# Expert weight preparation and list scatters rearranged over the tiles of an attention stage

**Profiler page.** One profiled execution on the slowest core, in us unless ns is written; L12 is line 12 of the kernel. 1 busy time (PEld: TensorE's weight loads), 2 busy tenths in 40 slices (PEclk: granted clock), 3 DMA queues, 4 the chain that ended last, 5 costly groups with the idle time before them and its releaser, 6 DMA issues. The chain is left out here.

```text
span 1787.2 us, 32027 instructions
## 1 busy us (share of the span) xinstructions
PE 1453.6 (81%) x9221; PEld 887.5 (50%) x9285; DVE 1056.0 (59%) x2000; ACT 667.7 (37%) x1141; POOL 545.0 (30%) x568
## 2 busy tenths in 40 slices
PE   0998494948668695950599999999999998999998
PEld 0444252524334352530366666666666664777666
DVE  5675483938456575865244444444444444899999
ACT  1443252524233342530244444444444443444443
POOL 2103131221313131314121212121212211888886
PEclk9999696988789796985799999999999999999999
DMA  2324132232313242410244343434344343688886
GB/s 99 100 66 66 36 84 34 73 50 70 60 47 65 53 76 36 92 20 0 80 115 112 112 116 107 117 106 117 108 115 109 114 114 104 219 259 256 259 260 228
DMA packets 115022, 190.05 MB, mean 106 GB/s; under 512 B 35280, under 2 KB 43472, under 8 KB 114992
## 3 DMA queue, kind: packets, MB, share of 16 engines
q1 hardware_dynamic: 79152, 107.80, 21.0%
q0 software_dynamic: 25216, 69.30, 15.0%
q10 hardware_dynamic: 10624, 12.58, 3.0%
HBM read 120.08 MB, written 69.53 MB: 106 GB/s over the span
## 5 line engine op out<-in xcount | busy, mean ns | idle before, releaser
L861 POOL DMA_INDIRECT xg<-xn_rows_scratch,rows x136 | 128.5, 945 | 525.5 <-PE psum L966 471.2
L498 ACT ACTIVATE k_diag<-k_turned,qk_inv 32x512 f32<-32x512 f32 x256 | 184.0, 719 | 236.7 <-DVE k_turned L631 234.3
L751 PE MATMUL psum<-ident,xs 128*128 128x128 f32 x256 | 48.3, 320 | 224.2 <-DVE xs L613 224.2
L949 PE MATMUL psum<-wi_hi,xgT_hi 128*128 x544 | 206.9, 380 | 0.3 <-DVE xgT_lo L912 0.3
L950 PE MATMUL psum<-wi_lo,xgT_hi 128*128 x544 | 206.8, 380 | 0.0
L951 PE MATMUL psum<-wi_hi,xgT_lo 128*128 x544 | 206.7, 380 | 0.0
L923 DVE SCALAR_TENSOR_TENSOR gated<-th,psum 128x256 f32<-128x256 f32 x136 | 57.3, 422 | 227.5 <-ACT th L894 227.5
L460 POOL TENSOR_TENSOR rstd<-rstd,minus_half 128x1 f32<-128x1 f32 x64 | 35.8, 560 | 479.9 <-DVE rstd L603 412.2
L912 DVE TENSOR_TENSOR xgT_lo<-psum,xgT_hi 128x512 f16<-128x512 f32 x136 | 94.1, 692 | 125.1 <-ACT xgT_hi L877 125.1
L877 ACT ACTIVATE xgT_hi<-psum 128x512 f16<-128x512 f32 x136 | 81.2, 597 | 183.4 <-PE psum L966 183.4
L751 PEld LDWEIGHTS psum<-ident,xs 128*128 128x128 f32 x256 | 31.6, 160 | 225.7 <-DVE xs L613 134.5
(11 more groups left out here) (214 smaller groups left out, 3449.3 us busy)
## 6 DMA issues: line engine op xcount, KB each, us to landing
expert_rows_scratch<-e_out SPq DMA_DIRECT2D x136, 256.0 KB, 3.2
xs<-in_x_rows SPq DMA_DIRECT2D x64, 256.0 KB, 3.1
xn_rows_scratch<-xs SPq DMA_DIRECT2D x64, 256.0 KB, 2.0
xr<-in_x_rows SPq DMA_DIRECT2D x64, 256.0 KB, 4.2
out<-final SPq DMA_DIRECT2D x64, 256.0 KB, 2.5
raw<-in_wi ACTq DMA_DIRECT2D x16, 512.0 KB
raw<-in_wo ACTq DMA_DIRECT2D x8, 512.0 KB, 3.5
rows<-lists_scratch SPq DMA_DIRECT2D x136, 0.5 KB, 2.0
```

What stands on the lines that cost most here:

```text
L498: last = a.activation(k_diag[s % 2][part, :, group, :], k_turned[part, :].rearrange("p (b c) -> p b c", c=GROUP), ACT.Copy, scale=sb["qk_i ...
L861: pool.indirect_dma_start(xg[s][:], None, dram["xn_rows"], IndirectOffsetOnAxis(rows[s][:, 0:1], 0)).then_inc(gathered[s], 16)
L949: m.matmul(banks[2 + o][:], xT_hi[o][:, k, :], weights("wi_hi", e, k), start=k == 0, stop=False)
```

**Starting point.**

- time, median of 3 runs: 1787.06 us (1783.92, 1787.06, 1794.67)
- span of the profiled execution (its own time): 1787.2 us
- attention stage: from about 45 us to about 840 us
- TensorE matmuls busy: 1453.6 us, 81% of the span
- VectorE busy: 1056.0 us, 59%
- ScalarE busy: 667.7 us, 37%
- GpSimd busy: 545.0 us, 30%
- mean granted TensorE clock: 0.919 of full
- the same from 80 to 760 us: 0.86 of full

**Reference program.**

```python
xn = layernorm(x)                                      # no gain, no bias
qkv = einsum('bsm,mhd->bshd', xn, Wqkv) + bqkv         # 16 heads, 96 = 3 x 32
q, k, v = split(qkv, 3, axis=-1)
attn = flash_attention(q, k, v)                        # '...hqd,...hkd->...hqk': over the head axis, causal
s = einsum('bshd,hdm->bsm', attn, Wout) + bout

logits = xn @ w_gate                                   # 8 experts
top_logits, top_idx = top_k(logits, 2)
weights = softmax(top_logits)
h0, h1 = ragged_dot(sorted_x, wi_0), ragged_dot(sorted_x, wi_1)   # rows sorted by expert
out_sorted = ragged_dot(silu(h0) * h1, wo)
ffn = weighted sum of the two rows of each token
x = x + s * silu(ffn)
```

**Modification.** The steps of an expert's preparation get other tiles of the turn. The load of wi goes from tile 5 to tile 1, the largest value from 6 to 2, the all-reduce from 7 to 3, the scale from 7 to 4, the high half from 7 to 4, the low half from tile 0 of the next turn to 5, the load of wo from tile 1 of the next turn to 6, its high half from tile 3 of the next turn to 7, its low half from tile 4 of the next turn to tile 0. The 16 scatters of a list go out as 3, 3, 3, 3, 2, 2 in tiles 5, 6, 7 and, one turn later, 0, 1, 2, instead of 6, 6, 4 in tiles 5, 6, 7. The last three parts of the last list go out after the turns.

```diff
--- before.py
+++ after.py
@@ -438,6 +438,9 @@
                     g.memset(buf[:], 0.0).then_inc(pool_consts, 1)
                 pool.wait_ge(pool_consts, 1)
 
+                SHARES = (0, 3, 6, 9, 12, 14, 2 * T)
+                PARTS = len(SHARES) - 1
+
                 def scatter(u, part):
 
                     if part == 0:
@@ -447,10 +450,10 @@
                         pool.wait_ge(number_ready, u + 1)
                         pool.wait_ge(place_ready, u + 1)
                         pool.sem_inc(pool_gate, 1)
-                    for j in range(part * 3, min(T, part * 3 + 3)):
-                        for k in range(2):
-                            pool.indirect_dma_start(dram["lists"], IndirectOffsetOnAxis(place[:, k, j:j + 1], 0),
-                                                    number[:, j:j + 1], None).then_inc(scattered, 16)
+                    for n in range(SHARES[part], SHARES[part + 1]):
+                        j, k = n // 2, n % 2
+                        pool.indirect_dma_start(dram["lists"], IndirectOffsetOnAxis(place[:, k, j:j + 1], 0),
+                                                number[:, j:j + 1], None).then_inc(scattered, 16)
 
                 def body(u):
                     for s in range(T):
@@ -458,18 +461,22 @@
                         if in_range(i, TILES):
                             pool.wait_ge(var_ready, i + 1)
                             g.tensor_tensor(rstd[s % 2][:], rstd[s % 2][:], minus_half[:], ALU.pow).then_inc(rstd_ready, 1)
-                        if s == 7 and in_range(u, EXPERTS):
+                        if s == 3 and in_range(u, EXPERTS):
                             pool.wait_ge(mx_ready, u + 1)
                             pool.sem_inc(pool_gate, 1)
                             g.partition_all_reduce(mxa[:], mx[:], P, REDUCE_MAX).then_inc(mxa_ready, 1)
-                        if s == 4 and in_range(u - 1, EXPERTS):
+                        if s == 0 and in_range(u - 1, EXPERTS):
                             pool.wait_ge(wo_hi_ready, u)
                             g.tensor_tensor(of_expert(sb["wo_lo"], u - 1), wo_raw,
                                             of_expert(r32(sb["wo_hi"][:]), u - 1), ALU.subtract).then_inc(wo_lo_ready, 1)
                         if s >= 5 and in_range(u - 1, NB):
                             scatter(u - 1, s - 5)
+                        if s <= PARTS - 4 and in_range(u - 2, NB):
+                            scatter(u - 2, s + 3)
 
                 turns(pool, body, 2, NB, NB + 1)
+                for part in range(3, PARTS):
+                    scatter(NB - 1, part)
                 pool.wait_ge(scattered, 16 * 2 * T * NB)
 
             @block.scalar
@@ -499,23 +506,23 @@
                                                     k_turned[part, :].rearrange("p (b c) -> p b c", c=GROUP), ACT.Copy,
                                                     scale=sb["qk_inv"][part])
                             last.then_inc(k_diag_ready, 1)
-                        if s == 7 and in_range(u, EXPERTS):
+                        if s == 4 and in_range(u, EXPERTS):
                             act.wait_ge(wi_scale_ready, u + 1)
                             a.activation(of_expert(sb["wi_hi"], u), raw[:], ACT.Identity, scale=wi_scale[:]
                                          ).then_inc(wi_hi_ready, 1)
-                        if s == 1 and in_range(u - 1, EXPERTS):
-                            act.wait_ge(wi_lo_ready, u)
-                            act.dma_start(wo_raw, dram["wo"][bass.ds(u - 1, 1)].rearrange("o (k p) n -> p (o k) n", p=P)
+                        if s == 6 and in_range(u, EXPERTS):
+                            act.wait_ge(wi_lo_ready, u + 1)
+                            act.dma_start(wo_raw, dram["wo"][bass.ds(u, 1)].rearrange("o (k p) n -> p (o k) n", p=P)
                                           ).then_inc(wo_in, 16)
-                        if s == 5 and in_range(u, EXPERTS):
+                        if s == 1 and in_range(u, EXPERTS):
                             after(act, wo_lo_ready, u)
                             for k in range(2):
                                 act.dma_start(raw[:, :, FF * k:FF * k + FF],
                                               dram[f"wi_{k}"][bass.ds(u, 1)].rearrange("o (k p) n -> p (o k) n", p=P)
                                               ).then_inc(wi_in, 16)
-                        if s == 3 and in_range(u - 1, EXPERTS):
-                            act.wait_ge(wo_in, 16 * u)
-                            a.activation(of_expert(sb["wo_hi"], u - 1), wo_raw, ACT.Copy).then_inc(wo_hi_ready, 1)
+                        if s == 7 and in_range(u, EXPERTS):
+                            act.wait_ge(wo_in, 16 * (u + 1))
+                            a.activation(of_expert(sb["wo_hi"], u), wo_raw, ACT.Copy).then_inc(wo_hi_ready, 1)
 
                 turns(act, body, 1, NB, NB + 1)
 
@@ -631,11 +638,6 @@
                                 v.transpose(turned_to.rearrange("p (t h) -> p h t", h=HEADS),
                                             bank[:].rearrange("p (h d) -> p h d", h=HEADS)).then_inc(ready, 1)
 
-                        if s == 0 and in_range(u - 1, EXPERTS):
-                            dve.wait_ge(wi_hi_ready, u)
-                            v.scalar_tensor_tensor(out=of_expert(sb["wi_lo"], u - 1), in0=raw[:], scalar=wi_scale[:],
-                                                   in1=of_expert(sb["wi_hi"], u - 1), op0=ALU.mult, op1=ALU.subtract
-                                                   ).then_inc(wi_lo_ready, 1)
                         if s == 1 and in_range(u - 1, NB):
                             copy_side(u - 1)
                             choose_first(u - 1)
@@ -645,14 +647,19 @@
                             sum_weights(u - 1)
                         if s == 4 and in_range(u - 1, NB):
                             place_tokens(u - 1)
-                        if s == 6 and in_range(u, EXPERTS):
+                        if s == 2 and in_range(u, EXPERTS):
                             dve.wait_ge(wi_in, 32 * (u + 1))
                             v.tensor_reduce(mx[:], raw[:].rearrange("p k n -> p (k n)"), AX, ALU.max,
                                             apply_absolute_value=True).then_inc(mx_ready, 1)
-                        if s == 7 and in_range(u, EXPERTS):
+                        if s == 4 and in_range(u, EXPERTS):
                             dve.wait_ge(mxa_ready, u + 1)
                             power_scale(v, st, mxa[:], wi_scale[:], inv[:])
                             v.tensor_copy(sb["wi_inv"][:, bass.ds(u, 1)], inv[:]).then_inc(wi_scale_ready, 1)
+                        if s == 5 and in_range(u, EXPERTS):
+                            dve.wait_ge(wi_hi_ready, u + 1)
+                            v.scalar_tensor_tensor(out=of_expert(sb["wi_lo"], u), in0=raw[:], scalar=wi_scale[:],
+                                                   in1=of_expert(sb["wi_hi"], u), op0=ALU.mult, op1=ALU.subtract
+                                                   ).then_inc(wi_lo_ready, 1)
```

**Outcome.** The edit saved 2.8% of the run time.

| | before | after |
|---|---|---|
| time, median | 1786.72 us (4 runs) | 1737.62 us (4 runs, 1730.21 to 1744.0) |
| ratio of the times | | 0.9721, 95% interval 0.9682 to 0.9759 |
| span of the profiled execution | 1787.2 us | 1741.2 us |
| first rstd of turn 1 to first rstd of turn 7, a sixth of it | 98.95 us a turn | 91.04 us a turn |
| last rstd to the first instruction of VectorE in the expert stage | 85.8 us | 88.0 us |

The kernel became 2.8% faster, 49 us, where 137 us were forecast. A turn fell by 7.9 us and not by 22.

A forecast was written before the change was run, and what follows sets the result against it. VectorE was taken to bound the attention turn: 66 + 5.5 + 4 is 75.5 us, 22 less. Six turns give 132 us, last tiles and tail 5 to 10; 1787 less 137 is 1650 us, range 1608 to 1700.

The forecast's parts named there:

- a turn without stalls: Attention stage: a turn of 97.6 us less VectorE's stalls of 32 us would take about 66 us.
- VectorE's wait for rstd: Attention stage: the 13 us wait for GpSimd's rstd shrinks but stays, at 5 to 6 us a turn.
- The DMA term: wi load moved to tile 1: two to four scatters still overlap it, leaving 2 to 4 of 17 us a turn.
- Its wait for the all-reduce itself: Expert's weight preparation: VectorE no longer waits for the partition all-reduce, 26.4 us from 100 to 830 us, as scale comes later.
- The counter-case: Scatters in six of eight tiles slow row loads through two buffers, 4 us or more every tile, near 1810 us; slower 0.02.
- The tail: Last tiles and tail of the attention stage: some 5 to 10 us saved, as the last weights are done a turn earlier.

**Why the prediction was too far down.**

The direction was right, the size was not: 1650 us was forecast, with a range of 1608 to 1700 us, and the kernel took 1737.62 us. "A turn" is eight tiles of the attention stage, as a mean of the same six turns in each kernel.

**The main cause.** The 16 scatters that write each turn's token numbers into the experts' lists, 4 bytes beside 4 bytes, drain slowly (16 took 45 us with no other transfer issued beside them), and while they drain the other transfers are held up: beside them a store of a tile's rows was out for 13.8 us, where the median was 2.0 us once the targets lay 512 bytes apart. The change spreads them over six of eight tiles, where the tile's rows go out and come in through two buffers; the wait for these rows rose from 1.5 to 98.6 us in six turns, 16.4 us a turn. The same kernel without scatters took 72.6 us a turn and not 91.0; with all scatters but their targets 512 bytes apart, 72.9 us; with a tensor of their own and targets 4 bytes apart, 90.4 us. These three runs show it.

**The step that failed.** The sum took a turn without stalls, 66 us, added 5.5 us for VectorE's wait for rstd (the norm's factor, which GpSimd makes after the all-reduce), and gave 4 us to the DMAs, since only two to four scatters would still overlap the wi load. The DMA term was mis-sized: the scatters cost the changed kernel 18.5 us a turn (91.0 less 72.6). It looked at one transfer, wi, because that was the wait which the profile showed. But that wait names the transfer that VectorE came to first. In the kernel before, the rows were late beside the scatters too, and it passed unseen while VectorE stood still for wi anyway (16.98 us in tile 6 of the turn from 308.71 us). A row load and a row store of that turn, each with its view of landing (load: median in the last column; store: min/median/max):

```profile
354.37 0.34 SPq L420 DMA_DIRECT2D xs<-in_x_rows  x1
xs<-in_x_rows SPq DMA_DIRECT2D x1, 256.0 KB, 9.7
...
360.76 0.35 SPq L424 DMA_DIRECT2D xn_rows_scratch<-xs  x1
DMA to landing us min/median/max: 26.1/26.1/26.1
```

The load of wi (1 MB) was under way beside them, so these rows alone don't tell the scatters' part. With only the weight steps moved and the scatters put as before, the wait for wi goes, 23.2 us a turn of waits for rows come instead, and the time stays (1790.16 us, ratio 1.0014).

**What held.** The other terms came out near their sizes. VectorE's wait for rstd behind the all-reduce was to keep 5 to 6 us a turn, and it kept 5.1. Its wait for the all-reduce itself went. For the load of wi 2 to 4 us were left, and 2.2 were measured. And a turn was put at 75.5 us: without scatters, or with their targets 512 bytes apart, it took 72.6 and 72.9 us. The 15.5 us between the forecast and the measured turn are about the wait for rows (16.4 us), for which the sum had no term.

**The counter-case.** The prediction had the right mechanism in its sentence on the other side, scatters in six of eight tiles against two row buffers, at 4 us or more in every tile. It came to 98.6 us in 48 tiles, 2.1 us a tile: half as much, too little to make the kernel slower and enough to take two thirds of the gain. It was given as a case apart, where it belonged in the sum as a term with a mean of its own. The kernel before had the price in its trace, where the last 16 scatters ran at the end of the stage:

```profile
810.53 1.20 POOL L452 DMA_INDIRECT lists_scratch<-number,place  x1 [3.84 <-DVE place L590]
...
859.10 0.23 DVE L905 TENSOR_SCALAR half_inv<-inv_of 128x136 f32<-128x136 f32 x1 [30.27 <-PEq L411]
```

That is 48.6 us, 3 us each, so that by this price a burst of three fills a tile of 8 to 9 us (an estimate).

**The tail.** 5 to 10 us were to be saved in the last tiles and the tail. The last seven tiles took 3.3 us less (71.2 to 67.9 us from rstd to rstd), and the tail behind them got 2.2 us longer (85.8 to 88.0 us): seven scatters of the last list but one are now issued there, and GpSimd waits 16.06 us for them before it may start the last list.

**Why four row buffers gave 40 us and not all.** With four buffers the wait for rows went to nothing and the kernel took 1697.44 us, 82.9 us a turn. That is still 10.3 us a turn, or 62 us in six, over the kernel without scatters. VectorE waited 20.9 us for wi in the six turns, and 22.0 us for copies by ScalarE, which itself waited 26.6 us for wo; the six waits that the profile calls "remote" are 34.1 us, and what they wait for is open. Four buffers hide the late rows; the weight loads stay late.

**Size or distance.** The page "DMA: Bandwidth & Descriptors" of the Trainium skill says under "Specifications" that a transfer reaches line rate from 512 bytes up, and that below that the engine does a read-modify-write. If size alone decided, the scatters to targets 512 bytes apart would be as slow as the others, as both write 4 bytes at a time; the runs show 72.9 us against 90.4 us a turn, so the distance decides here. That neighbouring writes wait for one another would fit both, but no run here shows the step inside.

**The wait that remains.** In the kernel after, the all-reduce has 5.83 us of idle time by "issue" before it and the next rstd has 7.14 us, and behind this VectorE's wait of 5.1 us a turn lies. The page "GPSIMD Engine Reference" of the Trainium skill says under "Instruction dispatch" that the first call of a freshly loaded GpSimd kernel pays about 6 us for loading its code, with no instruction of its own in the profile. The trace agrees in size with its 5.83 us; it does not show that code is loaded in this time, and what the 7.14 us on the way back are is not shown either.

**What to carry to other kernels.**

Before work is moved away from a slow transfer, ask what else shares its time: the wait that the profile showed here was that of the first transfer VectorE came to, and with wi out of the way the rows took its place. Price a transfer where it runs alone, from its first issue to the end of the wait for it (here 45 us for 16 scatters of 512 bytes), and not by its bytes or by the issue time. Look at where small scattered writes land. Here, 512 bytes apart, the same 16 were done in 25.6 us, which is their issue, and the row transfers beside them kept their 2 to 3 us.

**What the runs showed of the hardware.**

- 128 numbers of 4 bytes, scattered to places that are neighbours in each list, took 2.8 us a scatter at the end of the stage, with the DMA engines busy for a share of 0.00 to 0.01 in the profile; 512 bytes apart they landed in 2.3 us (median) and, one after the other, in the 1.3 us from issue to issue.
- Other transfers suffer with them: beside a burst of three, a 256 KB store was out for 13.8 us and the next load for 9 us, where the medians were 2.0 and 2.7 us with the targets 512 bytes apart. The same 1.57 MB of weights, in the same 1328 packets, held the DMA engines for 23.4% of a stretch of 72 us with neighbouring targets and for 7.1% with the targets 512 bytes apart; in the six turns the DMA moved 64 and 79 GB/s, at a busy share of 0.48 and 0.25.
- The cost isn't in proportion: 8 scatters a turn cost 0.8 us, 16 cost 18.5 us.
- The distances between 4 and 512 bytes weren't tried, nor was a kernel whose expert stage reads such a spread list.
